# Order of a quarter's first turn, the opening and some loads in a cross-attention kernel with a table-coded feed-forward

### Which function is being tuned?

```python
def layer(x, ctx, mask, Wq, bq, Wk, bk, Wv, bv, lut, gate_idx, up_idx, down_idx):
    # x, ctx: (16, 256, 512) f32; mask (16, 1, 512); 16 heads of 16 dims
    n = layernorm(x)
    q, k, v = Wq @ n + bq, Wk @ ctx + bk, Wv @ ctx + bv        # each (16, 16 heads, 16, 512)
    dot = q.T @ k / sqrt(16)                                   # (16, 16 heads, 512, 512)
    m = mask_t * mask_s
    a = softmax(m * dot - (1 - m) * 1e6) * m
    x = x + a @ v
    n = layernorm(x)
    w = lut[idx]                                               # weights from a table of 16 values
    h = silu(n @ w_gate) * (n @ w_up)                          # 1376 hidden
    return x + h @ w_down
```

### What was edited?

In every quarter's first turn TensorE computes the new score pair ahead of the old quarter's last values, which now come behind the turn's first look-up; ScalarE takes them out behind the exponent and the look-up's copy. In the opening, both pieces of the first held projection stand behind the mask, VectorE's low part of Q stands ahead of the taking of K, ScalarE raises the held Q behind the first exponent, and VectorE cuts it a turn later. Of the loads, the Q stack of quarter 2 is issued at turn 2, the K stack of quarter 3 at turn 4, its Q stack at turn 8; the context and the mask of the second batch are issued at turn 7, behind a wait for the maxima, which had stood ahead of a spread of words at turn 6. The mask rows of quarter 3 are spread at turn 8.

```diff
@@ -77,7 +77,6 @@
 FIRST_STEPS = ((8,), (9,), (10,), (11, 12), (13, 14), (15,), (16,), (17,), (18,), (19, 20), (21,), (22,), (23,))
 EARLY = 6
 NEXT_JOBS = {9: ("k", 0), 11: ("q", 0), 17: ("v", 0), 19: ("v", 1), 25: ("k", 1), 27: ("q", 1)}
-STACK_TURNS = (4, 5)
 MAX_TURNS = ((6, 13, 21, 29), (5, 13, 21))
 
 TWICE = (57, 59, 61)
@@ -469,10 +468,11 @@
                 sp.dma_start(cm[:], ctx[bass.ds(b, 1), :, :].rearrange("o (p t) f -> p (o t) f", p=P)
                              ).then_inc(ctx_in, 16)
 
-            def stack(b, s, readers):
+            def stack(b, s, readers, names="kq"):
 
                 half, g2 = s // 2, s % 2
-                for which, name in enumerate("kq"):
+                for name in names:
+                    which = "kq".index(name)
                     dst, parts = {"q": (qs, QPART), "k": (ks, KPART)}[name]
                     src = parts_of(name, b, half)
                     sp.wait_ge(parts_rdy, b * 4 + 2 * half + which + 1)
@@ -504,7 +504,7 @@
                 spread_words(sp, j)
             sp.wait_ge(max0_in, 32)
             sp.wait_ge(hold_done, len(HELD))
-            stack(0, 2, 0)
+            stack(0, 2, 0, "k")
 
             def load_group(n):
 
@@ -514,16 +514,23 @@
 
             def body(b, par, last=False):
                 for turn in range(TURNS):
+                    if b == 0 and turn == QTURNS - 1:
+                        sp.wait_ge(max_in, 32)
+                        load_context(1, 1)
                     for j in range(REPS, -(-GROUPS // 2)):
                         if spread_turn(j) + (j == REPS + 1) == b * TURNS + turn:
-                            if j == REPS + 1:
-                                sp.wait_ge(max_in, 32)
                             spread_words(sp, j)
+                    if turn == 2 and not last:
+                        stack(0, 2, 0, "q")
                     if turn == 3 and not last:
                         load_rows(1)
-                    if turn == 5 and not last:
-                        load_context(1, 1)
-                    if turn == STACK_TURNS[b]:
+                    if turn == 4 and not last:
+                        stack(0, 3, 0, "k")
+                    if turn == 8 and not last:
+                        sp.wait_ge(stack_in[3], NSTACK // 2)
+                        settle(sp, settled)
+                        stack(0, 3, 0, "q")
+                    if turn == 5 and last:
                         stack(b, 3, b * TURNS)
                     if turn in (2, 10, 18, 26):
                         gather(b, turn // QTURNS)
@@ -615,8 +622,7 @@
             mask_values(0, 0, 0)
             pool.wait_ge(max0_in, 32)
             pool.wait_ge(mrow_out, 16 * (2 * MASKS + B))
-            for s in (2, 3):
-                spread_mask(pool, 0, s)
+            spread_mask(pool, 0, 2)
             for k in range(FIRST_GROUPS, FIRST_GROUPS + IDXS):
                 load_indices(k)
 
@@ -669,6 +675,8 @@
                 for turn in range(TURNS):
                     if turn == 0:
                         load_tm(b, par)
+                    if b == 0 and turn == 8:
+                        spread_mask(pool, 0, 3)
                     if b == 0 and turn == 10:
                         mask_values(0, 0, 1)
                     if turn == 9 and not last:
@@ -713,8 +721,8 @@
 
                 act.wait_ge(pv_done, n * 4 + 4)
                 if n == 0:
-                    for s in (2, 3):
-                        act.wait_ge(stack_in[s], NSTACK)
+                    act.wait_ge(stack_in[2], NSTACK)
+                    act.wait_ge(stack_in[3], NSTACK // 2)
                 wait(act, gathered[p2], before * GATHER)
                 act.activation(o_sb[:, p2, :], ps_o[:], ACT.Copy).then_inc(o_rdy, 1)
 
@@ -761,13 +769,13 @@
                 for m in range(TURNS):
                     g, pp = m // PAIRS, m % PAIRS
                     s = g // 4
-                    if m % QTURNS == 0 and not (b == 0 and s == 0):
-                        take_out(b * 4 + (s - 1), (s - 1) % 2, b * 2 + (-1, 0, 0, 1)[s])
                     act.wait_ge(t_done, b * TURNS + (m + 1))
                     if pp == 0:
                         wait(act, pv_done, b * 16 + (g - 1))
                     act.activation(probs[:, g % 2, 2 * pp:2 * pp + 2, :], ps_t[:], ACT.Exp,
                                    scale=0.25).then_inc(exp_done, 1)
+                    if (b, m) == (0, 0):
+                        raise_part(("q", 0, 1))
                     if m - 1 in MAX_TURNS[b]:
                         max_rows(act, b * 4 + MAX_TURNS[b].index(m - 1) + 1)
                     for n in looks_at(b, m):
@@ -775,6 +783,8 @@
                         k, part = n // 2, n % 2
                         act.activation(w[:, part, k * GROUP:k * GROUP + group_width(k)], look_place(n)[:, 0:group_width(k)],
                                        ACT.Copy).then_inc(look_out, 1)
+                    if m % QTURNS == 0 and not (b == 0 and s == 0):
+                        take_out(b * 4 + (s - 1), (s - 1) % 2, b * 2 + (-1, 0, 0, 1)[s])
                     if not last and m - 1 in NEXT_JOBS and NEXT_JOBS[m - 1][0] in "kq":
                         name, half = NEXT_JOBS[m - 1]
                         raise_part((name, b + 1, half))
@@ -799,7 +809,6 @@
             max_rows(act, 0)
             raise_part(("k", 0, 1))
             take_stack(("qs", 0, 1))
-            raise_part(("q", 0, 1))
             act.wait_ge(blank_out, 16)
             batches(body)
 
@@ -1019,8 +1028,8 @@
             take_rows(0, 0, 0, "q")
             mask_low()
             cut_high(("q", 0, 0), 0)
+            cut_low(dve, ("q", 0, 0), 0)
             take_rows(0, 0, 0, "k")
-            cut_low(dve, ("q", 0, 0), 0)
             full(("mask", 0, 0))
             dve.tensor_copy(mcol[:].rearrange("p b j -> p (b j)"), place_of(("mask", 0, 0))[:, 0:B * 4]
                             ).then_inc(ring_out, 1)
@@ -1093,7 +1102,7 @@
                     for k in range(1, GROUPS):
                         if hot_turn(k, 0) == b * TURNS + m:
                             hot(k, 0)
-                    if m == 0 and not last:
+                    if m == 1 and not last:
                         cut_high(("q", 0, 1), 3)
                         cut_low(dve, ("q", 0, 1), 3)
                     if m == 30 and not last:
@@ -1271,9 +1280,7 @@
             for e in FIRST:
                 fill(e)
                 if e == ("mask", 0, 0):
-                    project(*HELD[0], pieces=(1,))
-                if e == ("ks", 0, 0):
-                    project(*HELD[0], pieces=(3,)).then_inc(hold_done, 1)
+                    project(*HELD[0]).then_inc(hold_done, 1)
                 if e[0] == "step" and e[2] in (1, 2, 3, 4):
                     ins = project(*HELD[1], pieces=(e[2] - 1,))
                     if e[2] == 4:
@@ -1311,10 +1318,6 @@
                         for e in made[:1]:
                             fill(e)
                     if m % QTURNS == 0:
-                        if g > 0:
-                            values(b, par, g - 1)
-                        elif b > 0:
-                            values(b - 1, 1 - par, STEPS - 1)
                         if b * 4 + s == 0:
                             pe.wait_ge(max0_in, 32)
                         wait(pe, max_in, (b * 4 + s) * 32)
@@ -1327,8 +1330,10 @@
                         look_up(n)
                     for e in made[1:2]:
                         fill(e)
-                    if pp == 0 and j > 0:
+                    if pp == 0 and g > 0:
                         values(b, par, g - 1)
+                    elif pp == 0 and b > 0:
+                        values(b - 1, 1 - par, STEPS - 1)
                     for n in looks[1:]:
                         look_up(n)
                     for e in made[2:]:
```

### What did one profiled run look like?

One profiled execution on the slowest core, in us unless ns is written; L12 is line 12 of the kernel. 1 busy time (PEld: TensorE's weight loads), 2 busy tenths in 40 slices (PEclk: granted clock), 3 DMA queues, 4 the chain that ended last, 5 costly groups with the idle time before them and its releaser, 6 DMA issues.

```text
span 284.5 us, 6159 instructions; the slowest of 8 cores (282.0 to 284.5 us)
## 1 busy us (share of the span) xinstructions
PE 269.4 (95%) x2448; PEld 141.2 (50%) x2448; DVE 196.8 (69%) x333; ACT 150.4 (53%) x223; POOL 77.4 (27%) x112
## 2 busy tenths in 40 slices
PE   8789979699999999899999999999899999999995
PEld 3256533133345333333333332437788656888764
DVE  7769899948976967999989998710764642454311
ACT  1382687646885885888897988775111020111100
POOL 7418441431432233681134401240240100000000
PEclk9999999979999999999999999999999999999999
DMA  5949399893498556499986664311112010000001
GB/s 122 239 107 328 118 261 329 247 332 91 142 279 254 192 191 216 144 239 302 263 300 224 179 219 150 90 47 56 53 63 76 0 39 37 0 3 2 0 37 38
DMA packets 23132, 42.75 MB, mean 150 GB/s; under 512 B 4716, under 2 KB 6964, under 8 KB 23104
## 3 DMA queue, kind: packets, MB, share of 16 engines
q1 hardware_dynamic: 16384, 27.73, 30.2%
q0 software_dynamic: 5024, 13.69, 16.9%
q10 hardware_dynamic: 1696, 0.94, 1.3%
HBM read 16.84 MB, written 2.51 MB: 68 GB/s over the span
## 4 chain that ended last, share of the span: by engine, by line
PE 67%; DVE 13%; issue 7%; DMA 7%; SPq 2%; ACTq 1%; ACT 1%; POOL 0%; DVEq 0%
PE ps_j L1186 14%; PE ps_u L1352 9%; PE ps_d L1369 9%; PE ps_g L1352 9%; PE ps_s L1194 8%; PE ps_o L1259 6%; DVE mx L916 4%; PE ps_t L1194 4%; DVE onehot L927 4%; DMA qs<-mt 3%; DMA wk_sb<-wk 3%; PE ps_s L1169 3%; PE ps_s L1164 1%; PE ps_g L1369 1%; SPq L418 1%
## 5 line engine op out<-in xcount | busy, mean ns | idle before, releaser
L916 DVE TENSOR_REDUCE mx<-ps_s 128x2 f32<-128x1024 f32 x64 | 76.6, 1218 | 8.3 <-PE ps_s L1194 8.1
L769 ACT ACTIVATE probs<-ps_t 128x1024 f32<-128x1024 f32 x64 | 65.5, 1023 | 28.7 <-PE ps_t L1194 27.3
L1186 PE MATMUL ps_j<-onehot,diag 128*32 128x512 fp8e4 (+1 forms) x1008 | 66.4, 384 | 1.3 <-DVE onehot L927 0.7
L927 DVE TENSOR_SCALAR onehot<-spread,bits 128x1024 uint32<-128x1024 uint32 (+1 forms) x66 | 49.3, 780 | 1.8 <-PE ps_s L1186 0.9
L776 ACT ACTIVATE w<-ps_j 128x512 f16<-128x512 f32 (+1 forms) x63 | 37.4, 594 | 5.4 <-PE ps_j L1186 3.2
L1186 PEld LDWEIGHTS ps_j<-onehot,diag 128*32 128x32 f16 x1008 | 21.3, 96 | 36.1 <-issue 13.7
L580 POOL DMA_DIRECT2D idx_sb<-idx x33 | 22.0, 667 | 53.4 <-ACT words L435 52.7
L821 ACT ACTIVATE sil<-ps_g,scales 128x256 f32<-128x256 f32 (+1 forms) x22 | 10.4, 473 | 49.3 <-PE ps_g L1352 46.2
L1194 PE MATMUL ps_s<-ks,qs 64*128 64x512 f32 x128 | 31.8, 495 | 2.2 <-DVE mx L916 2.2
L1352 PE MATMUL ps_u<-xt,w 128*128 128x256 f16 (+1 forms) x264 | 32.4, 273 | 1.0 <-DVE hf L1127 1.0
L1259 PE MATMUL ps_o<-probs,vt 128*17 128x512 f32 x256 | 33.2, 594 | 0.1
(11 more groups left out here) (147 smaller groups left out, 232.6 us busy)
## 6 DMA issues: line engine op xcount, KB each, us to landing
spread<-words SPq DMA_DIRECT2D x64, 256.0 KB, 4.1
idx_sb<-idx POOLq DMA_DIRECT2D x32, 256.0 KB, 4.5
ks<-kp SPq DMA_DIRECT2D x12, 128.0 KB, 3.7
qs<-qp SPq DMA_DIRECT2D x12, 128.0 KB, 3.6
xn<-x SPq DMA_DIRECT2D x2, 512.0 KB, 5.1
cm<-ctx SPq DMA_DIRECT2D x2, 512.0 KB, 7.3
num<-o_sb SPq DMA_DIRECT2D x32, 32.0 KB
rows<-x POOLq DMA_DIRECT2D x4, 256.0 KB, 3.4
```

Source lines behind the costliest of these rows:

```text
L769: act.activation(probs[:, g % 2, 2 * pp:2 * pp + 2, :], ps_t[:], ACT.Exp, scale=0.25).then_inc(exp_done, 1)
L916: dve.tensor_reduce(mx[:, s % 2, col:16:8], place_of(("step", b, n)), X, ALU.max).then_inc(ring_out, 1)
L927: ins = dve.tensor_scalar(onehot[:, k % 2, t, :, 0:n], half, (3, 1)[t], bits16[:].bitcast(U32), (ALU.logical_shift_left, ALU.logical_shift ...
L1186: ins = pe.matmul(look_place(n)[Q * g:Q * g + Q, 0:wide], diag[:, part, e, :], ones[:, e // 2:2 * wide:2], start=e == 0, stop=e == LQ - 1)
```

### What were the times without the change?

| | us |
|---|---|
| median of 3 runs | 288.97 (288.26 to 289.07) |
| profiled execution, its own time | 286.29 |
| its span on the slowest core (others 282.0 to 283.8) | 284.5 |
| TensorE busy over the span | 269.4 (95%) |
| VectorE busy | 196.8 (69%) |
| ScalarE busy | 150.4 (53%) |
| TensorE's score pairs kept waiting by `qs<-mt`, the maxima's load | 2.8 in 2 waits |
| context load `cm<-ctx`, 512 KB, median from issue to landing | 7.3 |
| spread of words `spread<-words`, 256 KB each, the same | 4.1 |
| stack loads `ks<-o_sb` and `qs<-rows`, 128 KB each, the same | 5.3 and 5.1 |

### What did the forecast say?

TensorE was taken to set the pace where the change acts, VectorE close behind. Its moved waits summed to -0.65 - 0.4 - 0.9 + 1.0 = -0.95 us, giving 288.0 us, range 285.9 to 290.7.

### Did it help?

The edit cost 2.6% of the run time.

The changed kernel takes 295.91 us (median of 4 runs, 295.24 to 297.51) against 288.64 us: 7.3 us more, ratio 1.0259 with an interval of 1.0213 to 1.0306. It is slower, and outside the range that was forecast. A few executions of some kernels ran longer, most of them with a lower granted clock on one die; every median and ratio here leaves them out. The execution profiled took 296.26 us; its slowest core, again core 2, has a span of 294.4 us against 284.5 us.

What follows compares the result with a forecast made beforehand.

Steps and rivals of the forecast that it cites:

- The context's move only relieves the maxima: First of the quarters' first turns: the context's load (512 KB) moves behind the maxima's, which should land some 1.9 us earlier.
- The maxima land 1.9 us earlier: First of the quarters' first turns: with context and half the last stacking behind it, the maxima's load lands 1.9 us earlier.
- A net gain of 0.9 us in that turn: First of the quarters' first turns: earlier maxima, less 1.05 us of values no longer filling the wait, gain 0.9 us.
- The second batch's start loses 1.0 us: Second batch's start: without the values in front, the wait of 0.19 us for the maxima's load grows by 1.0 us.
- The other quarters: about nothing: First turns of the other quarters: the maxima's loads had landed or nearly so, so the change is about nothing.
- The opening brings 0.65 us: Opening: with the held K projection's second half behind the mask, the first score step starts about 0.65 us earlier.
- The earlier first exponents bring 0.4 us: TensorE's second score pair: ScalarE's raise of held Q (0.63 us) moves behind the first exponent; only 0.4 us counted.
- The strongest way to the slower side: Maxima land no earlier, second batch's quarters each expose half a microsecond: 291.0 us; slower by over 0.3% had 0.26.

### Why was the prediction wrong?

The prediction was 288.0 us, from 285.9 to 290.7; the time is 295.9 us, 7.3 us above the kernel before. **The main cause is the second batch's context load, held back behind SyncE's wait for the maxima.** It is issued at 55.7 instead of 50.2 us and lands 9.3 instead of 6.3 us later, at 65.0 us. K's projection of the second batch, which is due in turn 9, has TensorE stand idle for 3.8 us (4.3 us on the mean of the cores) and then run at the lower of its two clocks. With this load and its mask alone put back, all else as changed, the kernel took 289.8 us: 6.1 us less. With the old order already in place, the load's return was worth 6.2 us. The second cause is the order of the first turn on TensorE: with the old order alone the kernel took 292.8 us, 3.1 us less. What remains of the change gains: with both put back it took 286.6 us, 0.8% below the kernel before.

Point by point:

- *The context's move only relieves the maxima.* This is the step that failed. The sum counted the load as traffic that gets out of the way and never asked who needs it: TensorE was ready for it at 61.35 us, 5.6 us after the new issue, and a load that takes 7.3 us by the page's median (6.3 us for this one of its two) could not be there. That alone would have made a wait of 0.7 to 1.7 us (an estimate from these numbers). The load then took 9.3 us: with the context issued ahead of the mask, both still late, it landed after 3.3 to 7.8 us and the kernel took 293.4 us, but VectorE then waited for the mask. The move also gave little relief: with the context issued early (46.8 us) and the new order, the maxima still reached the pair in 3.3 us.
- *The maxima land 1.9 us earlier.* Nearly right in size: from issue to pair it took 3.2 us instead of 4.9 us on the slowest core (3.2 instead of 4.5 us on the mean of four). The reason was half wrong, so the size is in part luck: it is still so (3.3 us) with the context back in its early place. What is left as a reason is that SyncE's queue has less in it there, the Q stack of quarter 3 foremost, which also lets the context go 3.4 us earlier than in the kernel before. No run moved that stack alone, so its share stays open.
- *A net gain of 0.9 us in that turn.* In the changed kernel the pair started 1.73 us earlier, but one turn later the lead was 0.08 us: the 1.05 us of values that the sum had counted came behind the wait, and they took 1.69 us, at a granted clock of 0.73 in 56 to 58 us and 0.50 in 58 to 60 us. What came next, the wait for the context, hides the rest. Where the context was early and the order new, the granted clock stayed at 1.00 there, and the pair of turn 10 started 10.3 us behind that of turn 7 (51.16 to 61.49 us), against 12.6 us in the kernel before (51.77 to 64.33 us), which ran 58 to 62 us at a clock of 0.67 and 0.50. This stretch alone gained 2.2 us, more than forecast, part of it clock. It was lost again later: the five further waits for the maxima are 5.2 us there, and 0.2 us in the kernel before.
- *The second batch's start loses 1.0 us.* The mechanism was right, the size was not: the bare wait was 2.29 us (before 0.19 us), and the turns around it took 3.3 us more. 1.05 us of it is the values that no longer fill the wait; the load took 6.2 us from issue to pair instead of 5.0 us, 0.5 us of which is that the issue of its two parts took 1.55 us instead of 1.06 us; and the values behind it took 1.93 us instead of 1.05 us at the lower clock. Why the load took longer was not tried.
- *The other quarters: about nothing.* This term failed too. On the slowest core they have four further waits of 0.3 to 1.0 us, 2.2 us together, where the kernel before has none. In all the new order costs 3.2 us (context early) or 3.1 us (context late).
- *The opening brings 0.65 us.* It brought nothing on the slowest core: the first score step starts at 19.41 us instead of 19.36 us; on the mean of the cores it is 19.27 instead of 19.53 us, among cores that lie 1.8 us apart. The projection's second half left its place ahead of the step, but K's stacking itself began at 17.68 instead of 17.02 us: VectorE took K at 14.83 instead of 13.95 us, behind the low part of Q that the change puts ahead of it. A load of mask values, for which VectorE waits ahead of that part, also ended 0.8 us later in this execution (11.34 instead of 10.55 us); the two shares were not separated.
- *The earlier first exponents bring 0.4 us.* The second pair did start at 35.15 instead of 36.34 us, but VectorE has no idle time there, and the score step that waits for it starts 24.64 us behind the first one against 24.67 us (at 44.05 and 44.03 us). The whole gain was swallowed, not part of it.
- *The strongest way to the slower side* named a spread of words issued ahead of the maxima. There is none: the spread stands behind the wait in both kernels. The price that I gave it, 291.0 us, was too low by 4.9 us, since the largest term was not in it.

On the clock, the Trainium skill's page "TensorE: Matmul & The Clock Gate" (Part 1: The HAM clock gate) says that the array is throttled unless kept busy, activity being what releases it. The trace agrees here: after the 3.83 us of idle time the granted clock of 64 to 68 us is 0.50, which is 1.2 GHz, and four matmuls take 3.75 us instead of 1.98 us; it was 0.993 over the kernel before and 0.977 over the changed one.

### What carries over to other kernels?

A load has two prices: what it crowds, and who waits for it. Before moving an issue, find its first reader in the program and add the load's time to landing, with some room, since the same load took 6.3 us in one place and 9.3 us in another. A wait put ahead of an issue in a program that is worked off in order delays everything behind it as well: SyncE issued nothing for 8.9 us here. Work that is ready belongs ahead of an instruction that waits for a transfer, not behind it, unless the wait is known to be over; here that was worth 3.1 us. A stretch of idle time on TensorE is to be priced with the low clock that can follow it: 3.8 us of idle time were followed by matmuls that took 1.8 us longer.

### What did the runs show of the hardware that was not expected?

- A load's time to landing did not fall when the engines had little to do. The context (512 KB) took 6.3 us on core 2 when it was issued into full queues (DMA share 0.98), and 9.3 us when it was issued behind 4 us at a share of 0.23: 51 GB/s were moved in the 4 us behind the issue, then 303 and 374. Issued ahead of the broadcast of the mask (2 KB to 128 partitions, 256 KB), not behind it, it took 3.3 to 7.8 us on four cores instead of 9.0 to 9.6 us, and the mask 6.5 to 8.8 us instead of 5.8 to 6.8 us. So the broadcast in front is part of it; what else held the queue in those 4 us is open.
- The small load of the maxima (two parts of 8 KB) takes about 3.2 us from issue to pair in the changed kernel on each of four cores, at a DMA share of 0.23, and 3.9 to 5.1 us in the kernel before, at 0.89 on core 2. The Trainium skill, "DMA: Bandwidth & Descriptors" (Anatomy of one DMA — SWDGE (gpsimd) path), gives about 2.0 us as the fixed part of a load on GpSimd's path; the runs here, on ScalarE's queue, have nothing below 3.0 us, but that is counted from the start of the first of two issues, which take 1.07 us together, to the reader's start.
- The low clock shows in the busy time: TensorE's rose from 269.4 to 273.3 us with the same 2448 matmuls. It does not follow every gap: after 1.94 us of idle time at the same place, in the kernel with the context early, the granted clock stayed at 1.00; after 1.79 us in the changed kernel it fell to 0.73 and 0.50 in the next two stretches of 2 us.
